# Steps ordered by array form, a shorter first pair, and expert quanta over 35 steps: a fused attention and expert kernel on eight cores

## The chip, the cores and the metric

The kernel runs on all 8 cores of one Trainium2 chip. Every core runs the same program on its own data. The metric is the device time of the slowest core in microseconds (us), the median of the runs shown. The cores do not exchange data.

## What is computed

A transformer block in float32 on x of shape (4, 1024, 256): a layer norm, then causal attention with 16 heads of 64 (with rotary positions) and a feed-forward of 32 experts that each take the 8 best positions' weighted sum, both added to x.

```
xn = layernorm(x)
q, k, v = split_heads(xn @ Wq), split_heads(xn @ Wk), split_heads(xn @ Wv)
q, k = apply_rope(q), apply_rope(k)
sim = einsum('bid,bjd->bij', q, k) * scale, -inf above the diagonal
attn_out = (softmax(sim) @ v, heads joined) @ Wo + bo
probs = softmax(xn @ gate_w.T + gate_b, over positions)
vals, idx = top 8 positions of each expert
merged[e] = sum over its 8 positions of xn[idx] * vals
h = gelu(merged[e] @ w1[e] + b1[e]);  o = h @ w2[e] + b2[e]
out[idx] += o * vals;  result = x + attn_out + out
```

## The kernel before

Two cores share a sequence; each computes 512 of its 1024 queries (64 of every 128) against all the keys, and all 32 experts of its sequence. The 16 heads are 8 pairs (P = 0 to 7). A pair is 5 steps (g = 0 to 4), so there are 40 steps (`STEPS`, line 48), and every engine walks through the same list in its own loop, with semaphores between them.

On TensorE (PE) a step holds, in this order: the scores of a set of key tiles (`scores`, L1039, mask L1044, into the banks pA and pB in turn, matmuls of the form 128x128); a fill, which is a projection of q, k or v for a later pair (`fill`, L1014 and L1002, into the bank pF); maxima of the next pair's scores (`shared`, L1066 with mask L1069, into the bank pM), from which a shift for its softmax comes; one quantum of the experts in two halves (`quantum`, L1113, 16 matmul records each, form 128x32, into the bank pX); sometimes a turn (`turn`, L1088: transposes of the hidden layer into pF); and the values (`values`, L1127, form 128x64, into pO). At g = 0 there is also the sum of the softmax of the pair before (`shared`, L1080, form 128x64, into pM), at g = 4 the transpose of the shift (L1073). "Form" is rows x columns of the array that a matmul uses; the profile prints it behind the tile names.

The maxima of a pair are ten items ("max", pair, set m, half h), m = 0 to 4, h = 0 or 1. `places_of` deals a step's shared items out to four places: behind the scores, behind the fill, between the two halves of the quantum, behind the quantum. At g = 4 the fill stands behind the first half of the quantum. All items after the first pair's use the one bank pM (a few of the last pair's use pX), so an item starts when its predecessor's result has been read.

VectorE (DVE) reads them: a maximum is a TENSOR_REDUCE (L760), then for a pair two small operations (L766, L768) give nm, PE transposes it, and L776 writes the shift into Q2. DVE also does the rotation's shuffle and multiplication (`rope`, L742 and L743), the low part of each q or k (`low`, L344), the reciprocals of the sums (`invert`, L838, one quarter in each of the steps g = 0 to 3), the low part of weights (L732), the reading of a quantum (`read_quantum`, L805, L808, L811), the operand of the next one (`experts_operand`, L793) and the spread of a turn (`turn`, L784, which reads pF and writes hm). It takes them strictly in the order of its loop. ScalarE (ACT) does the exponentials (L548), the high parts (L558, L565), the copies of values, outputs and sums, and GpSimd (POOL) the rest of the rotation (L431, L434), the sums of exponentials (L453) and the normalisation (L439). SyncE issues the experts' weights: 64 loads of 1 MB into a ring of 4 places (L419), each when PE has finished with the place (`slot_used`).

The waits that the change and the prediction touch:

```
pe.wait_ge(moe_read, n)
pe.wait_ge(hm_done, turns)
pe.wait_ge(shared_read, shared_before(x))
pe.wait_ge(ring_loaded[z % RING], (z // RING + 1) * 16)
```

By the first, quantum n waits until DVE has read the quantum before it; by the second a fill waits until every earlier turn has been spread; by the third an item waits until its bank's last result has been read; by the fourth a half quantum waits for its experts' weights.

There are 32 quanta, `QUANTA` (first and second layers of groups of 4 experts, in turn); quantum n stands in step n (`STEP_OF = QUANTUM`), so steps 32 to 39 have none. The turn of a group is in the step before its second layer, its gelu on ACT before that.

Ahead of the steps, from 35 to 54 us, the maxima of the first pair run on their own: ten items on the banks pM, pO and pF in turn, with small matmuls on ident between them (`warm`, L1181).

## Time and profile before

| what | us |
|---|---|
| median of 3 runs (342.62 to 346.57) | 343.8 |
| the profiled execution's own time | 345.41 |
| its span, core 4, the slowest | 343.5 |
| spans of the eight cores | 337.4 to 343.5 |
| PE busy in the span | 303.4 (88%) |
| DVE busy | 242.4 (71%) |
| POOL, ACT busy | 169.5, 166.8 (49% each) |

The busy time of an engine is the time in which an instruction of it was under way; for PE the ends of matmuls are modelled. In a timeline row the idle time before a group and the instruction that ended it stand in brackets. The granted clock is a share of TensorE's full clock: 1.00 is 2.4 GHz and 0.50 is 1.2 GHz.

### The profile page before, as it was taken

How to read it: one execution, taken by the hardware profiler on the slowest of the kernel's cores; microseconds unless marked ns; L12 is line 12 of the kernel's file. 1: busy time of each engine (PE TensorE's matmuls, PEld its weight loads, DVE VectorE, ACT ScalarE, POOL GpSimd, SP SyncE). 2: the span in 40 equal slices, each digit the busy share in tenths (PEclk: the TensorE clock that was granted, in tenths of full speed). 3: DMA queues.
4: the chain of work that ended last, by engine and by line, in shares of the span. 5: the costliest groups of instructions: out<-in, count | busy, mean ns of one | idle time of the engine just before them, and what ended most of it. 6: DMA issues, size and time to landing. Idle time of an engine off the chain costs nothing.

```text
span 343.5 us, 6535 instructions; the slowest of 8 cores (337.4 to 343.5 us)
## 1 busy us (share of the span) xinstructions
PE 303.4 (88%) x2440; PEld 202.7 (59%) x2440; DVE 242.4 (71%) x423; ACT 166.8 (49%) x232; POOL 169.5 (49%) x135
## 2 busy tenths in 40 slices
PE   8599398689889998999879998999899889859995
PEld 8589285455546754676357654765376446625883
DVE  0969967737758568866986678677875676694655
ACT  4587604436574366454546157626654554424220
POOL 5238904645353385438443564455534634391760
PEclk9788879969999999999999999999999989987999
DMA  6549300857997999999996999899869980200001
GB/s 177 189 135 285 164 0 2 298 193 235 311 307 239 292 322 339 343 324 326 350 321 179 340 302 312 247 319 335 308 244 318 325 269 5 74 1 2 0 2 61
DMA packets 13423, 75.54 MB, mean 220 GB/s; under 512 B 1744, under 2 KB 2896, under 8 KB 5072
## 3 DMA queue, kind: packets, MB, share of 16 engines
q1 hardware_dynamic: 11232, 70.00, 61.6%
q10 hardware_dynamic: 2160, 5.11, 4.8%
q8 instruction: 21, 0.34, 0.4%
q14 instruction: 10, 0.08, 0.1%
HBM read 74.58 MB, written 0.52 MB: 219 GB/s over the span
## 4 chain that ended last, share of the span: by engine, by line
PE 60%; DVE 16%; ACT 8%; issue 8%; POOL 4%; DMA 2%; ACTq 0%; DVEq 0%
PE pX L1113 13%; PE pO L1127 9%; PE pM L1066 6%; PE pB L1039 5%; PE pA L1039 5%; PE pF L1002 5%; PE pF L1014 3%; DVE parts L760 2%; DMA xn<-in_xp 2%; ACT Q L565 2%; PE pM L1069 2%; DVE swap L742 2%; POOL rot L434 2%; ACT Q L558 2%; PE pF L1165 2%
## 5 line engine op out<-in xcount | busy, mean ns | idle before, releaser
L453 POOL TENSOR_TENSOR acc<-acc,PT 128x896 f32<-128x896 f32 (+6 forms) x56 | 77.7, 1388 | 98.0 <-ACT PT L548 95.5
L760 DVE TENSOR_REDUCE parts<-pM 128x1 f32<-128x256 f32 (+1 forms) x70 | 35.3, 521 | 30.4 <-PE pM L1066 21.3
L431 POOL TENSOR_TENSOR swap<-swap,sin 128x512 f32<-128x512 f32 x23 | 29.4, 1277 | 52.0 <-DVE swap L742 52.0
L1066 PE MATMUL pM<-K,Q 128*128 128x256 f32 (+1 forms) x100 | 38.0, 414 | 15.2 <-ACT Q L565 6.6
L548 ACT ACTIVATE PT<-pA 128x1024 f32<-128x1024 f32 (+1 forms) x16 | 14.7, 919 | 64.7 <-PE pA L1044 60.7
L1014 PE MATMUL pF<-xT,wqk 128*128 128x512 f32 x132 | 36.5, 414 | 0.0
L344 DVE TENSOR_TENSOR K<-rot,K 64x512 fp32r<-64x512 f32 x30 | 34.8, 1159 | 2.0 <-ACT K L558 1.4
L1066 PEld LDWEIGHTS pM<-K,Q 128*128 128x128 f32 x100 | 20.0, 200 | 25.7 <-issue 16.2
L1113 PE MATMUL pX<-ring,hm 128*32 128x256 f32 x512 | 32.6, 383 | 1.9 <-DVE oe L811 0.8
L1127 PE MATMUL pO<-PT,V 128*64 128x448 f32 (+6 forms) x224 | 33.0, 411 | 1.3 <-ACT PT L548 1.3
L548 ACT ACTIVATE PT<-pB 128x1024 f32<-128x1024 f32 (+1 forms) x16 | 14.7, 919 | 39.3 <-PE pB L1044 39.3
L1113 PE MATMUL pX<-ring,mq 128*32 128x256 f32 x512 | 32.2, 383 | 1.6 <-DVE oe L811 0.8
L434 POOL TENSOR_TENSOR rot<-rot,swap 128x512 f32<-128x512 f32 x23 | 32.4, 1407 | 1.8
L838 DVE RECIPROCAL rcp<-rcp 128x128 f32<-128x128 f32 x28 | 26.5, 947 | 5.2 <-ACT rcp L589 4.8
L1014 PEld LDWEIGHTS pF<-xT,wqk 128*128 128x128 f32 x132 | 24.1, 195 | 9.3 <-issue 4.2
L760 DVE TENSOR_REDUCE nm<-pM 128x1 f32<-128x256 f32 (+1 forms) x30 | 16.3, 542 | 18.7 <-PE pM L1069 10.2
L1039 PE MATMUL pA<-Q,K 128*128 128x512 f32 (+7 forms) x128 | 25.9, 342 | 0.6 <-DVE Q L776 0.6
L1039 PEld LDWEIGHTS pA<-Q,K 128*128 128x128 f32 x128 | 20.7, 201 | 8.7 <-issue 7.7
L1039 PE MATMUL pB<-Q,K 128*128 128x448 f32 (+7 forms) x128 | 24.9, 332 | 0.5 <-DVE Q L776 0.5
L1127 PEld LDWEIGHTS pO<-PT,V 128*64 128x64 f32 x224 | 13.6, 140 | 19.8 <-issue 14.6
L1039 PEld LDWEIGHTS pB<-Q,K 128*128 128x128 f32 x128 | 19.7, 193 | 8.6 <-issue 7.6
L1113 PEld LDWEIGHTS pX<-ring,mq 128*32 128x32 f32 x512 | 14.4, 109 | 13.2 <-issue 1.8
(198 smaller groups left out, 549.8 us busy)
## 6 DMA issues: line engine op xcount, KB each, us to landing
ring<-in_w SPq DMA_DIRECT2D x64, 1024.0 KB, 8.7
qk_raw<-in_wqk ACTq DMA_DIRECT2D x7, 256.0 KB, 4.0
v_raw<-in_wv ACTq DMA_DIRECT2D x4, 256.0 KB, 8.0
xn<-in_wo ACTq DMA_DIRECT2D x1, 1024.0 KB, 11.4
xn<-in_xp SPq DMA_DIRECT2D x1, 512.0 KB, 7.5
xn<-in_xp ACTq DMA_DIRECT2D x1, 512.0 KB, 7.6
cos<-in_rot_cos SPq DMA_DIRECT2D x1, 512.0 KB, 7.6
sin<-in_rot_sin SPq DMA_DIRECT2D x1, 512.0 KB, 9.1
```

The source lines that it names most:

```text
L344: return dve.tensor_tensor(rest[(head(to),) + at], rot_of(ROPE[f])[head(h), :], first[(head(h),) + at].bitcast(F32), ALU.subtract)
L431: pool.tensor_tensor(turned, turned, table(sin, f), ALU.mult).then_inc(sin_done, 1)
L434: pool.tensor_tensor(rot_of(r), rot_of(r), swap_of(r), ALU.add).then_inc(rot_done, 1)
L453: pool.tensor_tensor(a, a, exps_of(P, g)[:, :, at:at + tile_width(j)], ALU.add).then_inc(acc_done, 1)
L548: act.activation(exps_of(P, g)[:, :, 0:w], bank_of(n)[:, :, 0:w], ACT.Exp, scale=SCALE).then_inc(exp_done, 1)
L760: op = dve.tensor_reduce(dst, shared_bank(x)[:, at:at + w], AX_X, ALU.max, negate=True)
L838: dve.reciprocal(rcp[:, q], rcp[:, q]).then_inc(rcp_done, 1)
L1014: mm = pe.matmul(shaped(bank, f), wqk[:, hw, k, z * P128:(z + 1) * P128], src, start=(a == 0), stop=(a == 3 * KT - 1))
L1039: pe.matmul(bank[:, h, at:at + w], keys[:, P % 2, h, k], queries[:, P % 2, h, OWN * j:], start=(a == 0 and at == 0), stop=False)
L1066: mm = pe.matmul(bank[:, at:at + w], Q1[:, pair % 2, h, i * P128:(i + 1) * P128], K1[:, pair % 2, h, k0:k0 + w], start=True, stop=not diag)
L1113: mm = pe.matmul(bank[32 * j:32 * j + E, :], left, right, start=(u == 0 and c == 0), stop=(u == 1 and c == 1))
L1127: mm = pe.matmul(pO[h * DH:(h + 1) * DH, OWN * j:], V[:, P // 2 % 2, j, col], exps_of(P, g)[:, h, at:at + tile_width(j)], start=(g == 0), ...
```

## The change

It has four parts. Quantum n moves to step n + n // 8, so that steps 8, 17 and 26 have none and the last is in step 34; the turns and gelus follow (turns from steps 3, 7, 11, 15, 18, 23, 27, 29 to 3, 8, 12, 17, 21, 26, 30, 32). Within a step PE now runs all work of the form 128x128 first (one item even ahead of the scores, one behind them, one behind the fill), then both halves of the quantum, then sum and values, and a turn behind the values; the ten maxima are spread 0, 2, 3, 3, 2 over g = 0 to 4 (`NEXT_MAX`), so g = 0 has none. DVE and ACT follow that order: DVE takes the first two items at the start of a step, inverts two quarters at g = 1 and none at g = 0, and ACT copies the sums later in its step. In the prologue the fill of k of pair 1 goes ahead of the first pair's maxima, these use two banks (pM, pO), and the small matmuls there are gone. The last pair's maxima all use pM.

```diff
-STEP_OF = QUANTUM
+STEP_OF = {q: n + n // 8 for q, n in QUANTUM.items()}
...
+NEXT_MAX = {0: [], 1: [(0, 0), (0, 1)], 2: [(1, 0), (1, 1), (2, 0)], 3: [(2, 1), (3, 0), (3, 1)], 4: [(4, 0), (4, 1)]}
...
 def places_of(P, g):
-    items = shared_of(P, g)
+    items = [x for x in shared_of(P, g) if x[0] != "sum"]
+    if len(items) < 3:
+        items = [None] * (3 - len(items)) + items
     if (P, g) == (0, 1):
-        items = [None, None] + items
-    elif g == 0:
-        items = items[:1] + [None] + items[1:]
-    return [[x for x in part if x] for part in (items[:1], items[1:2], items[2:3], items[3:])]
+        items = [None, None, items[1], items[2]]
+    items += [None] * (4 - len(items))
+    return [[x] if x else [] for x in items]
...
+INVERT_AT = [(), (0, 1), (2,), (3,), ()]
...
             if x in FIRST_SHARED:
-                return (pM, pO, pF)[SHARED[x] % 3]
-            return pX if x[:2] == ("max", PAIRS - 1) and x[2] >= 2 and x[3] else pM
+                return (pM, pO)[SHARED[x] % 2]
+            return pM
...
@@ scalar: the steps' loop @@
                 exp(P, g)
-                if g == 0 and P:
-                    copy_sums(P - 1)
...
                         load_weights((w[0], w[1] + 1))
+                if g == 0 and P:
+                    copy_sums(P - 1)
...
@@ vector: the steps' loop @@
-                for x in items[0]:
+                for x in items[0] + items[1]:
                     shared(x)
...
-                for x in items[1] + items[2] if g < SETS - 1 else []:
+                for x in items[2]:
                     shared(x)
...
-                if P and g < QT:
-                    invert(P - 1, g)
+                if P:
+                    for i in INVERT_AT[g]:
+                        invert(P - 1, i)
...
@@ tensor: fill @@
                 elif f in FIRST_FILLS[7:]:
-                    pe.wait_ge(shared_read, SHARED["max", 0, 4, 0] + 1)
+                    pe.wait_ge(cos_done, 1)
...
@@ tensor: ahead of the steps @@
-            for f in FIRST_FILLS[1:7]:
+            for f in FIRST_FILLS[1:]:
                 fill(f)
             pe.wait_ge(mask_made, 2)
+            for x in FIRST_SHARED[:10]:
+                shared(x)
+
             pe.wait_ge(cos_done, FIRST_ROPES)
-            warm(6, pX)
-            for n, x in enumerate(FIRST_SHARED[:10]):
-                shared(x)
-                warm(2 if n >= 2 else 0, pX)
...
-            fill(FIRST_FILLS[7])
             shared(("shift", 0))
...
@@ tensor: the steps' loop @@
+                for x in items[0]:
+                    shared(x)
                 scores(P, g)
...
-                for x in items[0]:
+                for x in items[1]:
                     shared(x)
...
-                for f in fills if g < SETS - 1 else []:
+                for f in fills:
                     fill(f)
-                for x in items[1] if g < SETS - 1 else []:
+                for x in items[2]:
                     shared(x)
                 if q:
...
                     quantum(q, 0)
-                if g == SETS - 1:
-                    for x in items[1]:
-                        shared(x)
-                    for f in fills:
-                        fill(f)
-                for x in items[2]:
-                    shared(x)
-                if q:
                     quantum(q, 1)
                 for x in items[3]:
                     shared(x)
-                if (P, g) in TURN_AT:
-                    turn(s, TURN_AT[P, g])
...
+                if P and g == 0:
+                    shared(("sum", P - 1))
                 values(P, g)
+                if (P, g) in TURN_AT:
+                    turn(s, TURN_AT[P, g])
```

Three places show what moved. On PE, step (3, 0), from the sum of pair 2 to the values, before:

```order
L1080 MATMUL pM<-acc,one 64x512 x2
L1014 MATMUL pF<-xT,wqk 128x512 x6
L1113 MATMUL pX<-ring,mq 32x256 x8
L1066 MATMUL pM<-K,Q 128x256
L1069 MATMUL pM<-mask,identb 128x256
L1066 MATMUL pM<-K,Q 128x256
L1113 MATMUL pX<-ring,mq 32x256 x8
```

and after, the same step from its scores on, and the start of step (3, 1):

```order
L1041 MATMUL pB<-Q,K 128x512 x4
L1046 MATMUL pB<-identb,mask 128x64 x2
L1016 MATMUL pF<-xT,wqk 128x512 x6
L1113 MATMUL pX<-ring,mq 32x256 x16
L1080 MATMUL pM<-acc,one 64x512 x2
L1127 MATMUL pO<-acc,V 64x512 x2
L1041 MATMUL pA<-Q,K 128x448 x4
```

The sum has gone behind the quantum, whose halves are joined, and the maxima of the step have gone to the next one.

On DVE, from the reciprocal of step (3, 0) to that of step (3, 1), before:

```order
L838 RECIPROCAL rcp<-rcp 128x128
L760 TENSOR_REDUCE nm<-pM 128x1
L760 TENSOR_REDUCE parts<-pM 128x1
L732 TENSOR_TENSOR wqk<-qk_raw,wqk 128x512
L808 TENSOR_TENSOR gh<-pX,gh 128x256
L793 TENSOR_TENSOR mq<-mT,own_expert 128x128
L784 TENSOR_TENSOR hm<-pF,own_expert 128x1024
L760 TENSOR_REDUCE nm<-pM 128x1 x2
L344 TENSOR_TENSOR K<-rot,K 64x512 x2
L838 RECIPROCAL rcp<-rcp 128x128
```

and after, steps (3, 1) and (3, 2), to the turn:

```order
L763 TENSOR_REDUCE nm<-pM 128x1
L763 TENSOR_REDUCE parts<-pM 128x1
L347 TENSOR_TENSOR K<-rot,K 64x512 x2
L841 RECIPROCAL rcp<-rcp 128x128 x2
L811 TENSOR_TENSOR gh<-pX,gh 128x256
L796 TENSOR_TENSOR mq<-mT,own_expert 128x128
L763 TENSOR_REDUCE nm<-pM 128x1 x2
L763 TENSOR_REDUCE parts<-pM 128x1
L841 RECIPROCAL rcp<-rcp 128x128
L787 TENSOR_TENSOR hm<-pF,own_expert 128x1024
```

Step (3, 1) now has two reciprocals ahead of the reading of its quantum, and the first reduction of step (3, 2) stands behind both; the turn's spread (now in step (3, 2), without a quantum) is still the last of its step on DVE.

On PE in the prologue, from the third maximum of the first pair on, before:

```order
L1066 MATMUL pF<-K,Q 128x512
L1069 MATMUL pF<-mask,identb 128x256
L1181 MATMUL pX<-ident 128x128 x2
L1066 MATMUL pM<-K,Q 128x512
L1069 MATMUL pM<-mask,identb 128x256
L1181 MATMUL pX<-ident 128x128 x2
L1066 MATMUL pO<-K,Q 128x512
```

and after:

```order
L1066 MATMUL pM<-K,Q 128x512
L1069 MATMUL pM<-mask,identb 128x256
L1066 MATMUL pO<-K,Q 128x512
L1069 MATMUL pO<-mask,identb 128x256
L1066 MATMUL pM<-K,Q 128x512
L1066 MATMUL pO<-K,Q 128x512
```

Two banks alternate instead of three, and nothing stands between the maxima.

## Rows read from the trace of the kernel before

**Rows 1.** The page: busy time, share of the span and instructions, and the chain's shares
```profile
PE 303.4 (88%) x2440; PEld 202.7 (59%) x2440; DVE 242.4 (71%) x423; ACT 166.8 (49%) x232; POOL 169.5 (49%) x135
...
PE 60%; DVE 16%; ACT 8%; issue 8%; POOL 4%; DMA 2%; ACTq 0%; DVEq 0%
```
**Rows 2.** Windows: length, busy time of PE, PEld, DVE, ACT, POOL, granted clock, DMA
```profile
26.00:35.00 9.00, 8.21 (x61) 7.96 (x59) 8.89 (x13) 7.21 (x13) 7.82 (x6) 0.81 0.97 292
...
94.90:130.15 35.25, 33.68 (x308) 21.00 (x306) 23.14 (x45) 19.18 (x26) 18.21 (x14) 1.00 0.91 290
130.15:165.95 35.80, 33.86 (x307) 20.95 (x306) 26.83 (x48) 18.55 (x26) 18.55 (x14) 1.00 1.00 335
...
239.10:277.20 38.10, 34.54 (x310) 21.31 (x308) 28.47 (x48) 19.32 (x26) 20.50 (x16) 0.99 0.87 300
...
310.20:343.50 33.30, 29.34 (x182) 21.72 (x182) 17.79 (x24) 8.31 (x11) 12.12 (x9) 0.94 0.05 17
```
**Rows 3.** Timeline of PE, steps (2, 2) to (3, 1): start, length, idle before
```profile
150.41 1.93 PE L1113 MATMUL pX<-ring,hm 128*32 128x256 f32 x32
152.28 1.08 PE L1127 MATMUL pO<-PT,V 128*64 128x384 f32 x8
...
154.51 0.36 PE L1066 MATMUL pM<-K,Q 128*128 128x256 f32 x1
...
154.95 1.53 PE L1014 MATMUL pF<-xT,wqk 128*128 128x512 f32 x6
...
168.13 1.66 PE L1014 MATMUL pF<-xT,wqk 128*128 128x512 f32 x6
170.58 1.07 PE L1113 MATMUL pX<-ring,mq 128*32 128x256 f32 x16 [0.78 <-DVE gh L805]
172.36 0.36 PE L1066 MATMUL pM<-K,Q 128*128 128x256 f32 x1 [0.72 <-ACT Q L565]
...
172.89 1.07 PE L1113 MATMUL pX<-ring,mq 128*32 128x256 f32 x16
173.90 0.39 PE L1066 MATMUL pM<-K,Q 128*128 128x256 f32 x1
...
179.24 1.70 PE L1002 MATMUL pF<-wv,xT 128*128 128x256 f32 x12 [1.53 <-DVE hm L784]
```
**Rows 4.** Timeline of DVE, steps (2, 4) to (3, 1)
```profile
167.06 3.01 DVE L344 TENSOR_TENSOR K<-rot,K 64x512 fp32r<-64x512 f32 x2
170.09 0.43 DVE L805 TENSOR_TENSOR gh<-pX,b 128x256 f32<-128x256 f32 x1
...
175.36 0.95 DVE L838 RECIPROCAL rcp<-rcp 128x128 f32<-128x128 f32 x1
...
177.97 1.22 DVE L784 TENSOR_TENSOR hm<-pF,own_expert 128x1024 f32<-128x1024 f32 x1
179.10 0.68 DVE L760 TENSOR_REDUCE nm<-pM 128x1 f32<-128x512 f32 x1
...
182.05 1.39 DVE L344 TENSOR_TENSOR K<-rot,K 64x512 fp32r<-64x512 f32 x2
```
**Rows 5.** Timeline of PE in the prologue and at the first scores
```profile
41.73 0.77 PE L1066 MATMUL pM<-K,Q 128*128 128x512 f32 x1 [4.54 <-issue]
...
42.53 1.06 PE L1181 MATMUL pX<-ident 128*128 128x128 f32 x4
...
50.70 1.66 PE L1014 MATMUL pF<-xT,wqk 128*128 128x512 f32 x6
54.11 1.15 PE L1039 MATMUL pA<-Q,K 128*128 128x512 f32 x4 [0.64 <-DVE Q L776]
```
**Rows 6.** Timeline of PE, the turn of step (5, 4) and the shift of (6, 4)
```profile
275.81 0.47 PE L1088 MATMUL pF<-ident,gh 128*128 128x128 f32 x2 [1.79 <-DVE rot L743]
...
308.14 0.45 PE L1073 MATMUL pM<-ident,nm 128*128 128x128 f32 x1 [3.81 <-DVE nm L768]
```
**Rows 7.** The ring's loads from 150 to 200 us, issue to landing
```profile
DMA to landing us min/median/max: 6.5/8.7/10.8
```

11 lines of the change are left out of this document (3 added, 8 removed).

## The prediction

> **What bounds the kernel now.** I read the page first, then the windows cut at the first scores of each pair, then the timelines of PE and DVE over steps (2, 2) to (3, 1), then the ends. PE is busy 88% of the span and holds 60% of the chain that ended last; DVE is next with 71% and 16% [rows 1]. Pairs 1 to 5 take 277.2 - 94.9 = 182.3 us, 36.5 each, with PE busy some 34 of them at a granted clock of 1.00, and DVE busy 23 to 28.5 [rows 2]. So PE is the bound, and what is not PE work in a pair is 1.5 to 3.5 us of waits. Most of these stand at g = 0: the first half of the quantum starts 0.78 us late, since DVE has not read the quantum before, and the first maximum 0.72 us late, since ACT has not written Q [rows 3]. DVE is late there because its low part of K takes 3.01 us in front of the reading [rows 4]. By start to start the two waits are nearer 1.0 each: from the fill's start at 168.13 to the quantum's at 170.58 are 2.45 us, where a fill's own row is 1.66 long and the next start can come a little before its end [rows 3]. The other waits are single: 1.53 for the spread of a turn in (3, 1) [rows 3], 1.79 for a turn behind a fill in (5, 4) and 3.81 for the shift of the last pair in (6, 4) [rows 6].
>
> **Term 1, the prologue.** The chain of maxima runs from 41.7 to the fill at 50.7; the fill is between it and the shift, and the first scores are at 54.1 [rows 5]. Gone are pairs of small matmuls (four records, 1.06 us long as a row at the half clock) behind each of the eight later maxima, and the fill. With two banks a maximum's matmuls (0.8 from 41.73 to 42.53) and its reduction (0.68 [rows 4]) alternate over two banks, so each item costs (0.8 + 0.68) / 2 = 0.75, and the eight end near 42.2 + 6.0 = 48.2; with 0.5 for the two small operations the transpose of the shift comes at 48.7 instead of 50.7 + 1.6 = 52.3. That is 3.5 us less: first scores at 50.6. The fill now stands ahead of the maxima, where PE waits for DVE anyway (the idle 4.54 us ahead of 41.73 [rows 5]). Bounds: -5 if DVE alone sets the pace; -1 if PE's clock stays at the half level and the merging matmuls behind it stretch.
>
> **Term 2, changes of array form.** Joined halves of a quantum take 152.28 - 150.41 = 1.87 us; a half between maxima takes 173.90 - 172.89 = 1.01, so two take 0.15 more. A maximum between halves takes 172.89 - 172.36 = 0.53, the same shape in a run of its own form 154.95 - 154.51 = 0.44 [rows 3]. At g = 0 this is 0.15 + 0.09, and some 0.1 for the second maximum, ahead of the values, and 0.1 for the sum beside the values; at g = 4 0.15 for the halves and 0.15 for the maximum ahead of them. So 0.75 a pair, 3.7 for pairs 1 to 5, 0.8 in pair 0 and 0.75 in pair 6. Bounds: nothing, and twice as much. The count of matmuls is otherwise the same (ten maxima a pair, moved).
>
> **Term 3, the waits that go in pairs 1 to 5.** At g = 0 there are no maxima now, so ACT has a whole step for Q: about 1.0 a pair. The quantum at g = 0: DVE now does rotation, shift and low K in that order at g = 4, and the quantum stands behind the fill; I work out its reading at 8.4 us after the start of g = 4 and the next quantum at 8.7, so that wait of 1.0 goes too, barely. Pair 1 shows less (its DVE is busy 23 only): 1.6. Together 1.6 + 4 x 2.0 = 9.6. The 1.53 in (3, 1), 1.7 with its latency, and the turn's wait in (5, 4), 2.0, go: the steps concerned have other turns. Bounds: 5 to 14.
>
> **Term 4, the quanta.** Steps 8, 17 and 26 lose 2.0 us of PE work each (1.87 and a change of form): -6.0 in pairs 1 to 5. Steps 32, 33 and 34 gain it in pair 6.
>
> **Term 5, the waits that come.** They are all on DVE's order. (a) At g = 1 DVE has both reductions, low K (1.39 to 3.01), two reciprocals of 0.95, the quantum's reading 0.43 and the operand 0.28, and only then the first reduction of g = 2, which frees pM for the maximum behind the scores. From the start of g = 1: second maximum's matmul at 3.5, its reduction to 4.4, low K to 6.0, reciprocals to 7.9, reading and operand to 8.6, reduction to 9.3; PE wants that bank at 6.7 + 0.4 + 1.3 = 8.4. So 0.9 a pair. Behind the maximum on PE is everything else of the step. (b) A turn is now behind the values, its spread (1.22) the last of the step on DVE, and the first reduction of the next step (0.68) behind it: about 0.1 + 1.22 + 0.68 = 2.0 us from the turn to a free pM, as 177.97 to 179.8 shows [rows 4]. PE has one maximum and the scores for cover, 1.0 us ahead of g = 4, 1.7 ahead of g = 2 and 3. Where the step has no quantum (8, 17, 26) PE arrives 2 us sooner and DVE does not. I work out 2.0 for the turn at step 8, 0.7 at 12, 1.2 at 17, 1.1 at 21 and 2.0 at 26, some 7. Together 4.5 + 7 = 11.5; I take 10, as low K is sometimes the shorter one. Bounds: 2 (DVE keeps up, as it is busy only 28 of 36 us) and 18.
>
> **Term 6, pair 0.** Steps 0 to 4 take 94.9 - 54.1 = 40.8. Off come 0.8 of form changes and about 1.9 for maxima that wait for reductions (four stood in one step, now three at most, and a whole quantum is between the two of step 1); the turn behind step 3 adds 1.0. So 39.1.
>
> **Term 7, pair 6.** It takes 310.2 - 277.2 = 33.0. Three more quanta add 6.0; the shift's 3.81 is covered by them, since DVE has 2 us more in each of steps (6, 2) and (6, 3), and about 2.6 of smaller waits go; form changes take off 0.75; the waits of term 5 come, with two turns (steps 30, 32), the low parts of Wo on DVE behind the second, and a shift that still waits 2 us for DVE: 5.5. A stretch at the half clock at its start (0.7) goes with the wait at (5, 4). That makes 36.6.
>
> **Term 8, the last pair and tail.** 33.3 now [rows 2], begun at the half clock after the 3.81 us wait: 0.8 less, 32.5. Its parts of the output projection are untouched.
>
> **The sum.** Pairs 1 to 5: 182.3 - 3.7 - 9.6 - 3.7 - 6.0 + 10.0 = 169.3. Span: 50.6 + 39.1 + 169.3 + 36.6 + 32.5 = 328.1, against 343.5. The profiled execution is 1.9 above its span (345.41), so 330.0; the median of the runs is 1.6 below the profiled one (343.8), so 328.4 us, 4.5% less.
>
> **Rival A: the new waits do not come.** DVE is idle 22% of a pair or more, and my schedule counts low K and the turns at their worst. Then term 5 is 2 and pair 6 loses some 3 of its 5.5: 328.4 - 8 - 3 = 317.4. Against it: DVE is a strict sequence, and the 1.53 us in (3, 1) shows that its backlog reaches PE.
>
> **Rival B: the ring.** A shorter pair asks for more weights a microsecond. In pair 2 the DMA engines are busy all of the time at 335 GB/s for 35.8 us [rows 2], some 12.0 MB. If pairs 2, 4 and 6, with five quanta each, cannot go faster than that, and DVE's waits stand too, they lose 2 to 3 us each: 336. A load takes 6.5 to 10.8 us [rows 7], and the time from a freed place to its next use is two steps less a half quantum, about 10.5 us at its shortest (g = 3 to g = 0). For the ring speaks that all 64 loads now spread over 35 steps and steps 8, 17 and 26 give it 6 us each to catch up; that is why I don't count it.
>
> **Rival C: given back.** The waits that go are DVE's and ACT's lateness, and both have the same work in a pair. If DVE's two reciprocals, turn and reductions cost at their upper bound in every pair (18 instead of 10) and term 3 gives 5 of 13, the time is 328.4 + 8 + 8 = 344: within 1%.
>
> **Rival D: the clock (slower).** PE was granted 0.81 from 26 to 35 us, where it was busy 8.21 of 9.0 with projections back to back, and 1.00 in the pairs, where it is busy 94% with waits between [rows 2]. If a denser pair brought 0.81 there too, 34 us of PE work would cost 34 x (1 / 0.81 - 1) = 8.0 more a pair. The forecast is 15.4 under the time before, so from two pairs on it is not faster, and with three it is slower: 328.4 + 24 = 352. The Trainium skill ("TensorE: Matmul & The Clock Gate", Part 1) states such a limit, 13/16 of the clock for a whole die once a third core runs dense matmuls, held while the load lasts; by it all eight cores here would be at 0.81 through the pairs. The row of pair 2 at 1.00 with all cores at work speaks against that, and I give it little.
>
> **How the numbers follow.** Forecast 0.53, with 322 to 335; rival A 0.20 (313 to 322); rival B 0.12 (333 to 340); rival C 0.10; rival D 0.05. Range 316 to 340: it leaves out the lower part of A, most of C and D. A measurement of this kernel can tell about 1% from no change. Faster by over 1% (under 340.4): 0.53 + 0.20 + 0.11 + 0.01 = 0.85. Within 1%: 0.01 of B, 0.08 of C: 0.09. Slower: 0.01 of C and D: 0.06.
>
> **What would show it.** Right: first scores near 50.6; no idle time ahead of the quantum or a maximum at g = 0; pairs 1, 3 and 5 under 34 us and 2 and 4 near 34.5; idle time on PE ahead of the second maximum of g = 2, ended by a reduction on DVE, and ahead of that of the step behind a turn; the shift of pair 7 waiting about 2 us. Wrong: PE waiting for ring loads or for nothing shown (B), DVE busy over 90% of a pair and pairs at 36 (C), granted clock under 0.95 between 95 and 275 us (D), pairs at 32 to 33 (A).

## The result, and the profile after

The changed kernel takes 347.98 us (median of 4 runs, 346.26 to 350.31) where the kernel before takes 344.25 on the same chip (4 runs, 342.62 to 346.57): a ratio of 1.0092, 95% interval 1.0056 to 1.0127. It is slower by about 1%. The forecast was 328.4, range 316 to 340: wrong in sign and outside the range.

The page of the changed kernel: busy time, then slices of the span, then the shares of the chain.

```profile
PE 299.3 (86%) x2396; PEld 200.3 (58%) x2396; DVE 251.3 (73%) x423; ACT 166.4 (48%) x232; POOL 166.3 (48%) x135
...
PEclk9899556999999989989999999899989999888999
...
GB/s 198 166 229 296 55 0 2 257 257 290 311 302 309 310 32 276 315 343 323 283 320 270 196 248 288 275 310 279 341 43 263 285 311 298 347 36 0 0 2 61
...
PE 55%; DVE 25%; DMA 7%; issue 6%; ACT 5%; POOL 1%; ACTq 0%; DVEq 0%
```

Beside [rows 1] the reader sees that PE's share of the chain fell from 60% to 55% and DVE's rose from 16% to 25%, DMA's from 2% to 7%. Two slices in the middle, near 125 and 250 us, move 32 and 43 GB/s. They lie behind steps 8 and 26, which have no quantum: the four places of the ring are full there and nothing frees one.

The windows, cut at the first scores of each pair (the first of them is the stretch from the prologue's maxima to the first scores); columns as in [rows 2].

```profile
34.40:51.50 17.10, 11.39 (x48) 6.35 (x48) 14.87 (x26) 5.27 (x8) 8.14 (x5) 0.50 0.10 32
51.50:93.90 42.40, 34.99 (x291) 21.64 (x287) 30.77 (x56) 21.72 (x30) 22.71 (x18) 0.92 0.75 219
93.90:128.60 34.70, 32.37 (x273) 20.86 (x273) 25.02 (x44) 17.93 (x25) 18.29 (x15) 0.95 0.80 244
128.60:167.60 39.00, 34.61 (x308) 21.84 (x306) 28.43 (x48) 18.66 (x26) 18.62 (x15) 0.96 0.98 308
167.60:201.20 33.60, 30.96 (x276) 20.12 (x274) 27.27 (x46) 18.02 (x25) 18.52 (x15) 1.00 0.76 260
201.20:238.30 37.10, 34.10 (x308) 21.95 (x306) 28.32 (x48) 18.54 (x26) 18.46 (x15) 0.95 0.89 290
238.30:274.40 36.10, 32.12 (x275) 21.48 (x273) 27.46 (x46) 17.91 (x25) 18.44 (x15) 0.95 0.69 234
274.40:314.70 40.30, 34.06 (x298) 20.56 (x296) 28.08 (x41) 16.77 (x22) 15.93 (x12) 0.92 0.71 227
314.70:346.20 31.50, 27.64 (x184) 20.96 (x182) 17.81 (x24) 8.81 (x11) 12.04 (x8) 0.98 0.05 17
```

Set against the forecast, in us on the slowest core:

| stretch | before | predicted | after |
|---|---|---|---|
| first scores | 54.1 | 50.6 | 51.5 |
| pair 0 | 40.8 | 39.1 | 42.4 |
| pairs 1 to 5 | 182.3 | 169.3 | 180.5 |
| pair 6 | 33.0 | 36.6 | 40.3 |
| last pair and tail | 33.3 | 32.5 | 31.5 |
| span | 343.5 | 328.1 | 346.2 |

Pairs 1 to 5 give back all but 1.8 us of what was bought for them, and pair 6 pays 7.3 for the three quanta it took over. Three places show how.

**A small operation on DVE that takes 1.19 us.** The two minima that close a pair's maxima, then PE's shift, at step (3, 4); timelines of PE, DVE and POOL.

```profile
195.71 1.62 PE L1016 MATMUL pF<-xT,wqk 128*128 128x512 f32 x6
198.49 0.30 PE L1073 MATMUL pM<-ident,nm 128*128 128x128 f32 x1 [1.16 <-DVE nm L771]
```
```profile
196.72 0.40 DVE L769 TENSOR_TENSOR parts<-parts 128x2 f32<-128x2 f32 x1
197.15 1.19 DVE L771 TENSOR_TENSOR nm<-parts 128x4 f32<-128x4 f32 x1
```
```profile
195.81 1.29 POOL L456 TENSOR_TENSOR acc<-acc,PT 128x512 f32<-128x512 f32 x1 [1.21 <-ACT PT L551]
197.05 1.27 POOL L442 TENSOR_TENSOR OT<-OC,rcp 128x512 f32<-128x512 f32 x1
```

L771 works on four columns and ends at 197.15 + 1.19 = 198.34; POOL's L442 ends at 197.05 + 1.27 = 198.32. L769 ends at 197.12, POOL's L456 at 197.10. Each small operation ends when the POOL operation that was under way ends. All eight executions of L771 in the changed kernel (min/median/max in ns):

```profile
L771 DVE TENSOR_TENSOR nm<-parts x8: 164/1185/1191, 48.9 to 309.0; 128x4 f32<-128x4 f32 x8
```

and the kernel before:

```profile
L768 DVE TENSOR_TENSOR nm<-parts x8: 163/165/1186, 50.7 to 306.8; 128x4 f32<-128x4 f32 x8
```

The same operation went from a median of 165 ns to 1185. It was already 1186 once before, at (6, 4), the 3.81 us wait of [rows 6]. And the first of the two minima was held in the kernel before too:

```profile
L766 DVE TENSOR_TENSOR parts<-parts x8: 163/509/1044, 50.5 to 305.7; 128x2 f32<-128x2 f32 x8
```

The coincidence holds throughout: in the traces of the fifteen kernels that have the two minima, over all cores, 1132 of these 1920 operations are longer than 0.3 us. Every one of the 1132 ends within 0.04 us of the end of a POOL operation, and none of them started with POOL idle.

**The ring in pair 2.** PE at step (2, 2), and the ring's loads from 140 to 160 us (count, KB each, median us to landing), first of the changed kernel, then of the kernel before.

```profile
146.41 1.07 PE L1113 MATMUL pX<-ring,mq 128*32 128x256 f32 x16
149.58 1.12 PE L1113 MATMUL pX<-ring,mq 128*32 128x256 f32 x16 [2.10 <-DMA ring<-in_w]
```
```profile
ring<-in_w SPq DMA_DIRECT2D x6, 1024.0 KB, 11.6
```
```profile
ring<-in_w SPq DMA_DIRECT2D x6, 1024.0 KB, 9.1
```

**A turn that ACT holds, and the half clock.** Step 26 = (5, 1), without a quantum: ACT, then PE. And PE at (6, 3) and (6, 4).

```profile
247.21 1.26 ACT L561 ACTIVATE K<-rot 64x512 fp32r<-64x512 f32 x2
248.50 1.27 ACT L568 ACTIVATE K<-rot 64x512 fp32r<-64x512 f32 x2
249.78 1.28 ACT L658 ACT_TABLE_LOAD   x1
251.07 0.42 ACT L658 ACTIVATE gh<-gh 128x256 f32<-128x256 f32 x1
251.40 0.58 ACT L576 ACTIVATE V<-pF 128x512 f32<-128x512 f32 x1
```
```profile
252.07 0.48 PE L1088 MATMUL pF<-ident,gh 128*128 128x128 f32 x2 [2.59 <-ACT gh L658]
...
299.48 0.38 PE L1066 MATMUL pM<-K,Q 128*128 128x256 f32 x1 [1.68 <-DVE parts L763]
...
301.92 2.97 PE L1113 MATMUL pX<-ring,hm 128*32 128x256 f32 x32
...
310.35 0.30 PE L1073 MATMUL pM<-ident,nm 128*128 128x128 f32 x1 [2.49 <-DVE nm L771]
310.58 3.40 PE L1113 MATMUL pX<-ring,hm 128*32 128x256 f32 x32
```

A quantum takes 1.93 us at the full clock [rows 3]; behind the waits of this pair two of them take 2.97 and 3.40, at a granted clock of 0.50 in part or throughout.

### The profile page after: what moved, and what is told of

Read it like the earlier page. It is cut to its first block, busy times and chain, and to the rows that moved or that the text cites. A ratio compares the mean times of both kernels' runs of the same rounds, so it can differ in the third digit from the quotient of the medians.

```text
span 346.2 us, 6442 instructions; the slowest of 8 cores (338.9 to 346.2 us)
## 1 busy us (share of the span) xinstructions
PE 299.3 (86%) x2396; PEld 200.3 (58%) x2396; DVE 251.3 (73%) x423; ACT 166.4 (48%) x232; POOL 166.3 (48%) x135
## 4 chain that ended last, share of the span: by engine, by line
PE 55%; DVE 25%; DMA 7%; issue 6%; ACT 5%; POOL 1%; ACTq 0%; DVEq 0%
PE pX L1113 13%; PE pO L1127 7%; PE pF L1016 6%; PE pM L1066 6%; DVE parts L763 5%; DMA ring<-in_w 5%; PE pA L1041 4%; PE pF L1004 4%; PE pB L1041 3%; DVE K L347 3%; DVE rcp L841 3%; DVE hm L787 2%; DMA xn<-in_xp 2%; PE pF L1165 2%; PE pM L1069 2%
## 5 line engine op out<-in xcount | busy, mean ns | idle before, releaser
L456 POOL TENSOR_TENSOR acc<-acc,PT 128x896 f32<-128x896 f32 (+6 forms) x56 | 75.9, 1356 | 109.8 <-ACT PT L551 107.9
L1066 PE MATMUL pM<-K,Q 128*128 128x256 f32 (+1 forms) x105 | 41.9, 433 | 24.4 <-DVE parts L763 8.6
L763 DVE TENSOR_REDUCE parts<-pM 128x1 f32<-128x256 f32 (+1 forms) x75 | 38.2, 526 | 25.3 <-PE pM L1066 17.1
L1066 PEld LDWEIGHTS pM<-K,Q 128*128 128x128 f32 x105 | 21.7, 207 | 32.8 <-issue 14.7
L1016 PE MATMUL pF<-xT,wqk 128*128 128x512 f32 x132 | 37.7, 424 | 0.0
L1113 PE MATMUL pX<-ring,hm 128*32 128x256 f32 x512 | 34.3, 413 | 0.0
L347 DVE TENSOR_TENSOR K<-rot,K 64x512 fp32r<-64x512 f32 x30 | 29.0, 966 | 1.4 <-ACT K L561 0.8
L841 DVE RECIPROCAL rcp<-rcp 128x128 f32<-128x128 f32 x28 | 25.5, 933 | 0.2
L1041 PE MATMUL pA<-Q,K 128*128 128x512 f32 (+7 forms) x128 | 24.5, 330 | 0.0
L1113 PEld LDWEIGHTS pX<-ring,hm 128*32 128x32 f32 x512 | 16.2, 118 | 13.3 <-issue 4.9
## 6 DMA issues: line engine op xcount, KB each, us to landing
ring<-in_w SPq DMA_DIRECT2D x64, 1024.0 KB, 9.1
xn<-in_wo ACTq DMA_DIRECT2D x1, 1024.0 KB, 11.6
```

Of the source, the lines that this page charges most:

```text
L347: return dve.tensor_tensor(rest[(head(to),) + at], rot_of(ROPE[f])[head(h), :], first[(head(h),) + at].bitcast(F32), ALU.subtract)
L456: pool.tensor_tensor(a, a, exps_of(P, g)[:, :, at:at + tile_width(j)], ALU.add).then_inc(acc_done, 1)
L763: op = dve.tensor_reduce(dst, shared_bank(x)[:, at:at + w], AX_X, ALU.max, negate=True)
L841: dve.reciprocal(rcp[:, q], rcp[:, q]).then_inc(rcp_done, 1)
L1016: mm = pe.matmul(shaped(bank, f), wqk[:, hw, k, z * P128:(z + 1) * P128], src, start=(a == 0), stop=(a == 3 * KT - 1))
L1041: pe.matmul(bank[:, h, at:at + w], keys[:, P % 2, h, k], queries[:, P % 2, h, OWN * j:], start=(a == 0 and at == 0), stop=False)
```

## The experiments

Ratios are to the kernel before on the same chip, with 95% intervals. The groups ran on different chips, so a ratio is compared with another of its own group where one is there. Lengths of pairs and steps, start of scores to start of scores, are read from the timelines; of pairs the median over the cores is given. The changed kernel on the first chip had 51.8 (first scores), 42.2 (pair 0), 177.4 (pairs 1 to 5), 40.3 (pair 6) and 28.7 (the last pair, up to PE's last matmul); the kernel before 52.5, 39.4, 182.2, 33.0 and 30.5. A wait "start to start", as the prediction and the recorded expectations give it, is some 0.17 us longer than the idle time in PE's row, because without a wait the next matmul starts a little before the last one's end: 0.88 for a row of 0.71.

### The parts of the change apart

**e1_no_spread**: the change with the old steps of the quanta.

```diff
-STEP_OF = {q: n + n // 8 for q, n in QUANTUM.items()}
+STEP_OF = QUANTUM
```

> The changed kernel with quantum n back in step n; order of steps and prologue stay changed. Theory S (the spread costs): pair 6 took 40.3 us on the slowest core against 33.0 before, and pairs 1 to 5 gave back only 1.8 of it, so without the spread pair 6 falls by some 5 and pairs 1, 3 and 5 rise by some 1 each: the ratio to the kernel before is 0.99 to 1.00. Theory W (the waits on DVE's order cost, whatever steps hold the quanta): the ratio stays at 1.005 to 1.012.

**e2_old_prologue**: the change with the old first pair of maxima (three banks, small matmuls behind each, the last fill behind them).

```diff
-                return (pM, pO)[SHARED[x] % 2]
+                return (pM, pO, pF)[SHARED[x] % 3]
...
-            for f in FIRST_FILLS[1:]:
+            for f in FIRST_FILLS[1:7]:
...
+                warm(2 if n >= 2 else 0, pX)
...
+            fill(FIRST_FILLS[7])
```

> The changed kernel with the prologue of before (small matmuls, three banks, the fill behind the maxima). Theory C (the clock: without the small matmuls PE stands at the half clock for longer, and what the shorter chain gains is lost in steps 0 and 1): ratio about that of the changed kernel, 1.005 to 1.01, and pair 0 on the slowest core back to 40 to 41 us with first scores at 53 to 54. If the shorter chain is worth its 2.6 us net, the ratio rises to 1.015 or more.

**e3_spread_only**: the kernel before with the spread and the last pair's maxima on one bank, without the order by form and the prologue.

```diff
-STEP_OF = QUANTUM
+STEP_OF = {q: n + n // 8 for q, n in QUANTUM.items()}
...
-            return pX if x[:2] == ("max", PAIRS - 1) and x[2] >= 2 and x[3] else pM
+            return pM
```

> The kernel before with the quanta spread over steps 0 to 34 and the last pair's maxima on pM, nothing else. Theory S: slower, ratio 1.01 or more, with pair 6 near 39 and pairs 1, 3 and 5 less than 2 shorter than before. Theory W: within 0.5% of before, as moving work out of a pair that PE bounds into one that has waits gives and takes the same.

**e4_prologue_only**: the kernel before with the new prologue alone.

```diff
-                return (pM, pO, pF)[SHARED[x] % 3]
+                return (pM, pO)[SHARED[x] % 2]
...
-                warm(2 if n >= 2 else 0, pX)
...
-            fill(FIRST_FILLS[7])
```

> The kernel before with only the new prologue. The chain of maxima is shorter by 2.6 us on the slowest core (first scores at 51.5 instead of 54.1): 0.992 if nothing takes it back. Theory C: the half clock holds until 55 to 58 us, steps 0 and 1 cost 1 to 3 more, ratio 0.997 to 1.003.

Measured, all on one chip (before 355.98 us there): e1 0.9985 (0.9966 to 1.0004), e2 1.0007 (0.9987 to 1.0027), e3 1.0106 (1.0085 to 1.0126), e4 0.9950 (0.9929 to 0.9971). So on the old order of steps the prologue is worth half a per cent, and the spread with the one bank costs one. The parts do not add up. The order by form is worth 1.0% where the spread is (from e3 to e2, both with the old prologue) and costs 0.35% where it is not (from e4 to e1, both with the new prologue; e1 has the one bank besides). The changed kernel itself did not run on this chip. The ratios of e1 and e3 are as theory S had them, e2 below both of its theories, e4 between its two.

In e1 pair 6 is 37.0 long where e2 and e3, with the spread, have 40.0 and 40.6. Pairs 1, 3 and 5 take 39.5, 36.8 and 35.5 in e1 and 37.3, 35.2 and 36.1 in e2: steps 8 and 17 give back 2.2 and 1.6 us, step 26 gives nothing, since a wait that it exposes stands in its place (an idle time of 2.59 in the changed kernel). In e3, on the old order, all three empty steps expose the turn: PE is idle ahead of it for 1.08 us at step 8 (until DVE's rotation), and for 1.41 and 3.46 at steps 17 and 26 (until ACT's gelu). That is where e3 loses what the spread took out. The last pair with its tail takes 33.3 in e1, which has the one bank without the spread, and 31.5 in e2: it is the spread that shortens it, not the one bank.

This chip granted another clock than the others. A window of e1, slowest core, at the end of pair 1 and in pair 2:

```profile
130.00:165.00 35.00, 33.36 (x265) 21.36 (x268) 25.18 (x42) 18.10 (x26) 15.23 (x12) 0.81 0.90 303
```

0.81, with stretches of 0.50 in it, stood from about 23 to 186 us in the profiles of this group, pairs 1 to 3 took up to 40 us, and the kernel before was at 356 us too. The exception is e2's profile, in which cores 0 and 1 had 1.00 there while cores 2 and 3 of the same die had 0.81. It is rival D's clock, but it came with the chip and not with the change. The Trainium skill ("TensorE: Matmul & The Clock Gate", Part 1) has this level, 13/16, for a whole die once a third core on it runs dense matmuls. The rows of this chip agree with the level up to 186 us. The 1.00 of [rows 2] on the first chip, with the same eight cores at work, does not agree, and neither do e2's two levels on one die.

**c0_changed_again**: the changed kernel unedited, as the yardstick of the next group.

> The changed kernel itself, beside the others on this chip. The first four runs were on a chip whose granted clock is 0.81 up to 186 us, where the kernel before takes 356 us. Every theory: 1.005 to 1.013 again if the loss doesn't hang on the clock; near 1.000 if it does, since PE-bound pairs then weigh more.

Measured 1.0043 (1.0019 to 1.0067), 346.53 us. With the first 1.0092 (1.0056 to 1.0127) the change costs 0.4 to 0.9%. The ring's wait at (2, 2) is smaller here (on four cores, the longest 1.74 us, instead of six and 2.10) with the same code: it varies without an edit.

### The new waits behind DVE's order

**e6_inverts_apart**: two reciprocals no longer stand in one step.

```diff
-INVERT_AT = [(), (0, 1), (2,), (3,), ()]
+INVERT_AT = [(), (0,), (1, 2), (3,), ()]
```

> The changed kernel with the reciprocals at g = 1, 2, 2, 3 instead of 1, 1, 2, 3. Theory W (the reciprocals delay the reduction that g = 2 waits for): the wait of 0.88 us behind the scores at g = 2 goes to about 0 in pairs 1 to 6, and comes back in part in g = 3 behind a turn; 2 to 5 us faster than the changed kernel. If the wait only moves, no difference.

Measured 0.9959 (0.9939 to 0.9979) beside c0's 1.0043, 3.0 us less (343.57 against 346.53). Step (1, 2) falls from 7.62 to 6.81; the wait of 0.71 in its row (0.88 start to start) is gone. Term 5(a) had it at 0.9 a pair. A part comes back where a turn precedes: step 18 grows from 7.39 to 7.92.

**e5_turn_ahead**: on PE the turn stands ahead of the values and the quantum's place, not behind.

```diff
+                if (P, g) in TURN_AT:
+                    turn(s, TURN_AT[P, g])
...
-                if (P, g) in TURN_AT:
-                    turn(s, TURN_AT[P, g])
```

> The changed kernel with the turn ahead of the values again (a change of form more, but its spread starts 1 us sooner). Theory T (the turn's spread delays the next step's reductions): the waits at steps 9, 13, 18 and 22 (1.5, 0.7, 0.7 and 1.8 us) fall by up to 1.0 each, 1 to 3 us faster than the changed kernel after 0.17 us each for the forms: ratio 0.996 to 1.002. If the form is worth more than the wait, ratio 1.004 to 1.008.

Measured 0.9965 (0.9943 to 0.9986). The turn's waits in steps 13 and 18 are gone and pair 6 falls from 40.3 to 36.9, pairs 1 to 5 stay (177.7). At step 26 the wait is still there, 3.61 in this kernel, since it is ACT's. So the turns are behind 3 us of pair 6.

**e8_item_between_halves**: one item stands between the halves of a quantum again.

```diff
-                for x in items[2]:
-                    shared(x)
                 if q:
...
                     quantum(q, 0)
+                for x in items[2]:
+                    shared(x)
+                if q:
                     quantum(q, 1)
```

> The changed kernel with the third item of a step again between the two halves of the quantum, four steps in five. Theory F (a change of form costs about 0.15 us of PE each way beyond a plain start): two more changes in some 28 steps, 0.24 us each, +6 to +7 us if PE is the bound there, ratio to before 1.02 to 1.03. If DVE sets the pace of these steps, the cost is hidden and the ratio is that of the changed kernel.

Measured 1.0232 (1.0212 to 1.0252), 1.9% over c0. Step g = 1 goes from 6.98 to 7.31, g = 3 gains 0.34 to 0.42, (1, 2) goes from 7.62 to 8.57. An item between the halves costs 0.33 here, so term 2 was too small if anything (it had 0.15 + 0.09); at g = 2 the longer stretch also pushes DVE's lateness on.

**e9_normalise_first**: on POOL the normalisation of the pair before stands ahead of the accumulation at g = 4.

```diff
-                accumulate(P, g)
                 if P and g == SETS - 1:
                     normalise(P - 1)
+                accumulate(P, g)
```

> The changed kernel with POOL's normalisation of a pair ahead of its sums in step g = 4, so that no POOL operation runs while DVE writes nm. Theory N: the small DVE operation on nm (L771, 128x4) takes 1.19 us where 0.16 was, in 7 of 8 pairs, because it is held until POOL's tensor operation ends; with POOL done earlier it is 0.16 to 0.5, the wait of the shift falls from 1.3 to 0.4 us, and the kernel is 4 to 7 us faster than the changed one (ratio 0.990 to 0.997 to before). Against it: the 1.19 has another cause and stays, ratio unchanged.

Measured 1.0030 (1.0015 to 1.0045), 0.1% under c0. The ratio that theory N expected, 0.990 to 0.997, did not come; its operation did. L771's median goes from 1186 to 164 ns: move POOL's operation, and DVE's is short. Step g = 4 falls from 6.87 to 5.96 in pairs 2 and 3, but only to 6.65 in pairs 4 and 5, where the first of the two minima is now held for 1.1 us. At (6, 4) L771 is held for 2261 ns, and that step grows from 8.46 to 9.46. What four pairs gain, pair 6 gives back (41.4).

**e7_small_matmuls**: the small matmuls of the old prologue are back.

```diff
+            warm(6, pX)
+            for n, x in enumerate(FIRST_SHARED[:10]):
+                shared(x)
+                warm(2 if n >= 2 else 0, pX)
```

> The changed kernel with the small matmuls of the prologue put back, the fill still ahead and two banks. Theory C (the half clock from 34 to 52 or 58 us comes from PE having nothing there): the clock is back at full by 48 us, step 0 takes 6.4 us on every core instead of 6.7 to 9.1, but the chain is 1 to 2 us longer: equal to the changed kernel within 0.3%. If the clock is not held up by them, 1 to 2 us slower.

Measured 1.0036 (0.9998 to 1.0075), no different from the change. The first scores come at 52.5 instead of 51.2 and pair 0 takes 40.2 instead of 41.6: the granted clock is back at full between 42 and 48 us on the eight cores instead of between 51 and 59. The two cancel: what the matmuls cost, the clock gives back in the first step.

**b1_no_spread_apart** and **b2_spread_between**: a version put together from what had been learned. b1 is the change without the spread, with the reciprocals apart and the last pair's maxima on two banks as before; b2 has, besides, the turn's spread on DVE between the first and the second reduction of the next step.

```diff
-STEP_OF = {q: n + n // 8 for q, n in QUANTUM.items()}
+STEP_OF = QUANTUM
...
-INVERT_AT = [(), (0, 1), (2,), (3,), ()]
+INVERT_AT = [(), (0,), (1, 2), (3,), ()]
...
-            return pM
+            return pX if x[:2] == ("max", PAIRS - 1) and x[2] >= 2 and x[3] else pM
```

> The changed kernel with quantum n in step n again, the reciprocals at g = 1, 2, 2, 3 and pX for half of the last pair's late maxima. If the spread cost 1% (the spread alone was 1.0106), the reciprocals 0.8% (1.0043 to 0.9959) and both add up: 0.985 to 0.990. If the two overlap: 0.993 to 0.997.

> The kernel b1 with DVE's spread of a turn moved from the end of its step to between the first and the second reduction of the next one. Theory T: the maximum behind the scores finds its bank free (waits of 0.7 to 1.8 us behind five turns go), the fill waits 0.3 to 0.9 instead: 1 to 3 us faster than b1. If the fill's wait takes all of it, equal to b1.

Measured 0.9926 (0.9897 to 0.9955) and 0.9919 (0.9893 to 0.9946), both faster than the kernel before. b1 is nearer to the overlap that its text names than to the sum, and b2 is equal to b1: theory T's gain did not come. Only the steps behind two of the turns fall by more than 0.1 us (step 4 from 7.99 to 7.47, step 28 from 7.40 to 7.26). In both kernels the minima at (6, 4) are held, the second of them for 2.26 us, and in b2 PE is idle for 5.5 us there ahead of the shift, on all cores.

### What holds the minima

**f3_reduce_minima**: in the changed kernel the two TENSOR_TENSOR minima become one TENSOR_REDUCE over six columns of each of the two heads (128x12 in its row). `parts` has eight columns a head instead of seven, and the new one starts as a constant. (The recorded text says eight columns and two constants; the edit reduces six and sets one.)

```diff
-                        dve.tensor_tensor(parts[:, :, 3:4], parts[:, :, 3:4], parts[:, :, 6:7], ALU.min).then_inc(part_min, 1)
-                        dve.wait_ge(part_min, pair + 1)
-                        dve.tensor_tensor(nm[:, :].rearrange("p (h r) -> p h r", h=2)[:, :, 2:4], parts[:, :, 2:4],
-                                          parts[:, :, 4:6], ALU.min).then_inc(nm_done, 1)
+                        dve.tensor_reduce(nm[:, :].rearrange("p (h r) -> p h r", h=2)[:, :, 2:4],
+                                          parts[:, :, 2:8].rearrange("p h (k r) -> p h r k", r=2), AX_X, ALU.min).then_inc(nm_done, 1)
```

> The changed kernel with the two minima of 128x2 and 128x4 that end a step's reductions at g = 3 and g = 4 (tensor_tensor operations of VectorE) made one tensor_reduce over eight columns of parts; the last two of these columns start as a constant. Theory H, that the tensor_tensor's end is held by the multiplication that GpSimd has under way (median 1.19 us in the changed kernel, 0.16 before): the reduction takes about 0.2 us, the wait for the shift at g = 4 falls from 1.3 to 0.3 us in six pairs and in the last two pairs by 1 to 2 us each, and the time falls by 4 to 7 us against the changed kernel run again (1.0043 of the kernel before), to about 0.986 to 0.993 of the kernel before. Theory Q, that the time at that place is the order of VectorE's queue behind ScalarE's normalisation and not the operation: the wait stays within 0.3 us of 1.3 and the time within 1 us of the changed kernel's.

**f5_before_reduce_minima**: the same edit in the kernel before.

> The kernel before with the same one tensor_reduce in place of the two minima. Theory H: there the median of the operation is already 0.16 us and only single places are held (3.8 us of wait for the shift at (6,4), and the last pair), so the time falls by 2 to 3 us, to 0.992 to 0.995. Theory Q: 0.998 to 1.002.

Measured 0.9856 (0.9827 to 0.9885) and 0.9870 (0.9845 to 0.9896), on one chip. The gain of f3 over the changed kernel, 1.9% against c0 and 2.4% against the first run, is as theory H had it or a little more; f5's 1.3% is more than its expectation, and pairs 1 to 5 gain there too (182.2 to 179.8): the row of L766 above shows why, as the first minimum was held in six of the eight pairs of the kernel before. First all eight reductions of f3, then DVE and POOL at the same place, step (3, 4), on core 4:

```profile
L770 DVE TENSOR_REDUCE nm<-parts x8: 166/166/169, 49.6 to 302.4; 128x4 f32<-128x12 f32 x8
```
```profile
193.93 0.17 DVE L770 TENSOR_REDUCE nm<-parts 128x4 f32<-128x12 f32 x1
```
```profile
193.01 1.30 POOL L456 TENSOR_TENSOR acc<-acc,PT 128x512 f32<-128x512 f32 x1 [1.20 <-ACT PT L552]
194.26 1.29 POOL L442 TENSOR_TENSOR OT<-OC,rcp 128x512 f32<-128x512 f32 x1
```

POOL's operation is under way (193.01 to 194.31) just as in the changed kernel, and the reduction takes 0.17 us all the same, eight times out of eight. Over all cores of the five kernels that have it, it runs 320 times, 229 of them wholly beside a POOL operation, and never takes more than 0.17 us. Step g = 4 falls from 6.87 to 5.97 in pairs 2 to 5 on core 4, and step (6, 4) from 8.46 to 5.40 in the median over the cores. The edit also makes one operation of two, which where neither is held start 0.20 us apart; e9 keeps both, and its step of 5.96 at (2, 4) and (3, 4) equals f3's 5.97, so that this part brings nothing there. PE's waits between 94 and 275 us, core 4 (total, times, longest), have at their head in the changed kernel

```profile
PE pM L1073 <- DVE nm L771: 4.6, 4, 1.2
PE pM L1066 <- DVE nm L763: 3.8, 4, 1.6
```

and in f3, where the line for the shift is not there any more,

```profile
PE pM L1065 <- DVE nm L764: 3.7, 4, 1.6
PE pM L1065 <- DVE parts L764: 3.2, 7, 1.4
```

So the place in DVE's queue, theory Q, does not make it wait. It takes two things together: a POOL operation under way (e9), and a TENSOR_TENSOR, which reads two tensors from SBUF where this reduction reads one (f3). The Trainium skill ("SBUF — State Buffer", SBUF: two separate sides) says that GpSimd and a VectorE operation with two SBUF inputs share a pair of ports under an exclusive lock, held for a whole instruction. The ends at 198.34 and 198.32 and the 0.17 us of the reduction agree with it. The traces also take the number of SBUF inputs and the kind of operation apart. In all twenty of them, over all cores, DVE's multiplication of the rotation (L743 before), a TENSOR_TENSOR of 128x512 that reads the bank pF and one tensor in SBUF, starts 1022 times beside a POOL TENSOR_TENSOR and takes 0.67 to 0.70 us each time, as with POOL idle (0.66 to 0.69). One half of the low K, a TENSOR_TENSOR of 64x512 with both inputs in SBUF, takes 0.68 to 0.69 us with POOL idle and 0.68 to 1.70 us, median 1.23, beside one.

And one comparison shows what the held minima account for: with the reduction in both, changed and before stand at 0.9856 and 0.9870 on the same chip. So the 0.4 to 0.9% that the change costs goes with the held minima. They account for the sign and not for the size of the miss: without them the change is worth 0.1%, where 4.5% were forecast, and f3's 339.7 us are still 11 over the forecast.

### The ring

**f1_wo_load_later**: in the changed kernel wo's megabyte is loaded at (5, 1) instead of (2, 0).

```diff
-                if (P, g) == (2, 0):
+                if (P, g) == (5, 1):
```

> The changed kernel with the load of wo (1 MB) issued at step (5,1) instead of (2,0). Theory R, that pair 2 is at the ring's limit only because wo's megabyte shares the queues with it: pair 2 falls by 2 to 3 us (a megabyte at the 330 GB/s of that stretch is 3.2 us), nothing is added in pair 5, where the first slot of the next pair's quanta is late anyway, and the time is 0.6 to 0.9% under the changed kernel run again, 0.995 to 0.998 of the kernel before. Rival: wo is spread thinly over the pair and the ring's late landings come from the three quanta that the spread moved out of pair 1 and the order of issues; then pair 2 stays at 36 us and the time at 1.004.

Measured 1.0072 (1.0047 to 1.0097): no gain beside c0's 1.0043, which is from another chip; theory R missed in its time. In its mechanism it holds: PE waits for the ring in pair 2 on six cores of the changed kernel (0.29 to 2.10 us) and on none here. On core 4 step (2, 2) takes 7.84 instead of 11.45, but the median of pair 2 falls only from 36.4, or 36.0 in c0, to 35.4. The slowest core is another one, and waits elsewhere set its end.

**f4_all_together**: b2 with the reduction and wo's load at (5, 3). Its edits are those of b2 and f3, and f1's with another step.

> The version without the spread, with the reciprocals one at g = 1, two at g = 2, one at g = 3, the last pair's maxima on two banks as before, the turn's spread issued between the first and the second reduction of the next step (these together 0.992), and with the minima as one reduction and wo's load at (5,3). If both theories above hold: 0.992 less 1.2 to 2.0% for the minima and less 0.6% for wo, 0.968 to 0.976, about 334 us. If neither: 0.992.

Measured 0.9653 (0.9628 to 0.9679), 332.67 us, 0.3% below the range in which both theories hold: the effects add, and a little more. Its windows of pairs 1 to 3, core 4:

```profile
92.40:126.00 33.60, 32.64 (x305) 21.09 (x306) 24.16 (x44) 18.68 (x26) 18.25 (x15) 1.00 1.00 311
126.00:159.50 33.50, 32.52 (x305) 21.00 (x305) 26.86 (x47) 18.41 (x27) 18.45 (x15) 1.00 1.00 319
159.50:194.60 35.10, 33.25 (x308) 21.35 (x308) 27.57 (x48) 17.92 (x26) 18.84 (x15) 1.00 1.00 322
```

The DMA share is 1.00 in each and the granted clock 1.00: with DVE's waits gone the ring is at its limit; PE waits for it three times (0.67, 0.37 and 1.34 us on this core, steps 15, 20 and 29). This is rival B, in another kernel than the one it was told of.

**g1_all_with_spread**: f4 with the spread and the one bank of the change put back.

```diff
-STEP_OF = QUANTUM
+STEP_OF = {q: n + n // 8 for q, n in QUANTUM.items()}
...
-            return pX if x[:2] == ("max", PAIRS - 1) and x[2] >= 2 and x[3] else pM
+            return pM
```

> The version all_together with the two parts of the change that it had undone put back: the spread of the quanta over steps 0 to 34 and the last pair's maxima on one bank. In all_together every ring load of pairs 1 to 5 lands 0.1 to 1.5 us before its use, so the ring's rate sets the time there. Theory S, that the spread loses because the load of three quanta (6 loads of 0.5 MB) is moved out of stretches where the ring then stands idle into the last pair: pairs 1 to 5 take 170 us or more together, the last scored pair grows by 4 to 7 us over its 31.0, and the time is 0.980 to 0.990 of the kernel before, over all_together's 0.965. Rival: with the waits gone the ring is what bounds pairs 1 to 5, and three quanta fewer there are worth up to 3 times 3.1 us, which pays the last pair; then 0.960 to 0.970.

**g2_wo_load_back**: f4 with wo's load at (2, 0).

```diff
-                if (P, g) == (5, 3):
+                if (P, g) == (2, 0):
```

> The version all_together with the load of wo back at step (2,0). With one version of the spread, f1, moving that load was worth nothing (1.0072 beside 1.0043). Theory R, that it costs only where no wait is left that hides it: pair 2 grows from 33.5 to 35.5 or 36.5 us on all cores (1 MB at 335 GB/s is 3.1 us) and the time is 0.970 to 0.975. Rival: the megabyte fits in beside the ring here too, and the time is within 0.3% of all_together's 0.965.

(In g1's text two figures are slips: a load is 1 MB, 1024.0 KB in the row above, not 0.5 MB, so three quanta are six loads of 3.1 us at the ring's rate and not three; the ratios expected are as stated.) Measured g1 0.9679 (0.9653 to 0.9705), g2 0.9686 (0.9649 to 0.9724), on one chip; f4 ran on another, with 0.9653 (0.9628 to 0.9679). Theory S missed and its rival fits: pairs 1 to 5 fall from 170.8 to 167.2 with the spread, pair 6 grows from 31.0 to 38.2, the last pair is 28.7 instead of 31.1, and the sum is the same. Two of g1's windows, pairs 1 and 3:

```profile
91.58:124.03 32.45, 31.11 (x273) 20.22 (x274) 23.73 (x43) 18.81 (x26) 18.28 (x15) 1.00 0.84 269
...
157.66:189.98 32.32, 31.04 (x274) 20.21 (x274) 25.89 (x45) 17.92 (x26) 18.50 (x15) 1.00 0.87 278
```

The spread's loss of 1% in e3 is thus not its own: it comes where a step without a quantum uncovers a wait, and the spread is worth nothing even where no wait stands behind it. wo's place is worth 1.1 us in pair 2 (33.5 to 34.6), where PE waits for the ring on all eight cores of g2 and on none of f4, and nothing that the time shows (0.3% with intervals of 0.25 and 0.4%). So g2 fits its rival rather than theory R.

## Why the prediction was wrong, step by step

The span came out at 346.2 against 328.1, 18.1 too short. The waits that were to go did go. What failed is that the pairs were filled with the operations' uncontended lengths and the full clock.

- **Term 1 (-3.5, measured -2.6 on the slowest core, -0.7 in the median over cores).** The chain of maxima is as told: the last one starts at 46.95 and the shift at 49.23. But PE is at half clock all the way (0.50 in the first window), and so is what follows, up to 58 us. Timeline of PE, changed kernel:

```profile
46.95 0.77 PE L1066 MATMUL pO<-K,Q 128*128 128x512 f32 x1
...
49.23 0.45 PE L1073 MATMUL pM<-ident,nm 128*128 128x128 f32 x1 [0.28 <-DVE nm L771]
49.60 1.94 PE L1206 MATMUL pX<-xn,hm 128*32 128x256 f32 x16
```

  and of the kernel before, the same operation:

```profile
52.39 1.07 PE L1209 MATMUL pX<-xn,hm 128*32 128x256 f32 x16
```

  This is the condition of the term's own bound, "-1 if PE's clock stays at the half level", which I should have taken: the small matmuls were what brought the clock back, as e7 shows.
- **Term 2 (-0.75 a pair).** The mechanism is right, and by e8 (0.33 an item) the size is too small.
- **Term 3 (-13.3 in pairs 1 to 5).** Right in what goes: step g = 0 takes 6.35 to 6.40 in all five pairs on core 4, with no wait, and the waits of 1.53 and 1.79 are gone. Its size can't be read by itself, as two maxima and their change of form left the same step. New, and in no term, is an idle time of 1.46 us at the first scores of pair 1, until DVE has written the shifted Q.
- **Term 4 (-6.0, +6.0).** Steps 8 and 17 are 1.8 and 1.6 shorter than steps 13 and 7 of the same g with a quantum; pair 6 pays 7.3. The balance of zero fails by waits and clock: net +1% in e3, within the measurement in g1.
- **Term 5 (+10).** (a) 0.88 measured for 0.9, confirmed by e6. (b) The waits behind the turns are where they were put: start to start 1.53 us for 2.0 behind step 8, 0.70 on most cores for 0.7 and for 1.2 behind 12 and 17, 1.78 for 1.1 behind 21. At step 26 PE is idle for 2.59 (2.8 start to start) where 2.0 were put, ahead of the turn and not behind it, and ACT ends it (two halves of K, a table load, the gelu), not DVE. The term left out the one wait that decides the sign: the shift at g = 4. Term 1 put the two minima at 0.5 together, and nothing in pairs 1 to 5 priced them higher; the shift waits for 1.16 behind L771's 1.19, and for 4.6 us at four places between 94 and 275 us. Against f3 that is 6.87 - 5.97 = 0.9 in each of pairs 2 to 5, 3.6 together. At (6, 4) the idle time is 2.49 where f3 has 1.08; the forecast had 2 us for that wait, so that 0.7 (2.67 start to start) was missing from it.
- **Term 6 (39.1, measured 42.4).** The first step takes 9.11 us at a mean clock of 0.62, against 6.36 at 1.00 before: 2.7 of the 3.3.
- **Term 7 (36.6, measured 40.3).** 2.5 from the half clock (2.97 + 3.40 for two quanta instead of 2 x 1.93), 0.7 from the held minima.
- **Term 8 (32.5, measured 31.5).** The term had only the half clock in it. What shortens the pair further goes with the spread: e1, with the one bank and without the spread, has 33.3; g1, with both, has 28.7 up to PE's last matmul against 31.1 in f4.
- **Rivals.** B is there once: step (2, 2) takes 11.45 instead of 7.84, 3.6 us from the ring's wait of 2.10 and the half clock behind it. C came nearest in what it says (the gain is given back), but not by the mechanism it names. D was put at 0.81; what came is the lower level, 0.50, in short stretches behind a wait of PE (from 123.1, 150.5, 218.7, 252.9, 300.7 and 310.9 us on core 4). What one costs shows in f1, where step 22 with the same turn's wait stands on core 3 with such a stretch and on core 4 without; windows of that step:

```profile
212.12:222.12 10.00, 8.39 (x69) 5.93 (x68) 6.23 (x10) 5.12 (x6) 2.56 (x2) 0.83 0.80 263
```
```profile
211.60:220.10 8.50, 6.89 (x68) 4.83 (x68) 6.13 (x10) 5.12 (x6) 2.56 (x2) 1.00 1.01 319
```

  1.5 us of PE time on the same matmuls. In the changed kernel core 4 has it at that step (10.02).

Together, against the forecast: held minima 3.6 + 0.7, half clock 2.7 + 2.5 + 1.5, the ring's step 3.6, step 26 0.8, first scores 0.9, last pair -1.0: 15.3 of the 18.1. These prices are read from single steps of core 4 and are in part estimates. The other 2.8 (0.6 in pair 0, 1.7 in pairs 1 to 5, 0.5 in pair 6) stay open; the half clock from 123.1 and from 252.9 us, in pairs 1 and 5, is not priced in this sum.

So two steps failed. The first is term 5, and with it the assumption that a DVE operation on a few columns costs 0.25 us wherever it stands: it costs up to 1.19 in pairs 2 to 5, and the experiments f3 and f5 show that this decides the sign. The second is the full clock, at which terms 1, 5, 6 and 7 priced PE's work behind a wait: the stretches at 0.50 cost 6.7 us and a part of the ring's 3.6, more than the minima do. Only its first stretch was tested by an edit (e7). Why the change is worth 0.1% and not 4.5% even without the held minima is thus read from the traces and not shown by a run. The profile of before held the evidence: L768 with a maximum of 1186 ns beside a median of 165, and the low K of 3.01 us beside 1.39 in [rows 4], which is a TENSOR_TENSOR with two inputs too, and stands beside POOL's work on the rotation (an operation of 1.28 us from 166.53 and one of 1.62 from 167.89). I read both as noise or as DVE's load, and took neither as a price that depends on what POOL does.

## What to carry to other kernels

When a schedule is shifted, look at the spread of durations (min/median/max) of each small operation on the engines' edges; a maximum seven times the median is a price that waits for a place, and an order that moves it under another engine's work pays it every time. Where DVE has a two-input operation on SBUF on the critical chain beside a busy POOL, a form with one SBUF input may be worth more than the whole reordering: here 1.3 to 2.4% for one edit. Removing work from a stretch (the three steps without a quantum) helps only if no wait stands behind it, and may bring nothing even then: f4 and g1, without and with the spread, are at 0.9653 and 0.9679. And parts of a change measured alone need not add up: the order by form was worth 1.0% with the spread and -0.35% without it.

## What the runs showed of the hardware that was not expected

- A DVE TENSOR_TENSOR of 128x2 or 128x4 with both inputs in SBUF takes 164 ns or up to 2261 ns (e9); the 1132 long ones ended within 0.04 us of the end of a POOL operation. A TENSOR_TENSOR with one input in PSUM was not held (0.67 to 0.70 us, 1022 times beside POOL). A TENSOR_REDUCE from 128x12 with the same result takes 166 to 169 ns, POOL busy or not.
- One of the chips granted 0.81 from 23 to 186 us to the four kernels profiled on it, but for two cores in one profile, and the kernel before took 356 us there against 344 to 345 on the others. Its times can't be set beside those of other chips.
- A wait of PE of 1.4 to 2.6 us was in six places on core 4 of the changed kernel followed by a short stretch at a granted clock of 0.50, and one such stretch costs 1.5 us of PE time in a dense step (f1, cores 3 and 4): a single wait can be dearer than its length. Not every wait of that length had it; the one of 1.46 us at 93.94 had none.
